# A two-layer decoder on eight cores: the quantiser's one-off weight steps and the bias columns moved to later pipeline steps, small vector work moved to other engines

**Profile.** The page is one execution under the profiler, slowest core; times in us unless marked ns, Lnnn a source line. Parts: engine busy times, 40 slices in busy tenths (PEclk is TensorE's granted clock), DMA queues, the critical chain, the costliest instruction groups (busy, mean ns, idle before and its releaser), DMA issues.

```text
span 263.5 us, 8571 instructions; the slowest of 8 cores (257.1 to 263.5 us)
## 1 busy us (share of the span) xinstructions
PE 226.6 (86%) x3620; PEld 169.6 (64%) x3620; DVE 165.9 (63%) x445; ACT 128.5 (49%) x249; POOL 117.8 (45%) x142
## 2 busy tenths in 40 slices
PE   6678897989859987999969999969979989788882
PEld 4335585877647865777768777757967766566431
DVE  4306698547997689558876762748467733955534
ACT  2344673556543656359526444434645724854042
POOL 6277886556862878378555321020364002620100
PEclk9765997789985899579979999986999999999998
DMA  6999700000000000000000000000000000000000
GB/s 125 308 320 335 273 7 4 0 5 2 2 2 0 6 2 2 0 5 1 2 2 4 5 2 2 2 0 4 0 1 2 4 0 2 0 2 0 2 0 20
DMA packets 1622, 9.63 MB, mean 37 GB/s; under 512 B 176, under 2 KB 560, under 8 KB 1072
## 3 DMA queue, kind: packets, MB, share of 16 engines
q1 hardware_dynamic: 1584, 9.08, 11.2%
HBM read 8.95 MB, written 0.13 MB: 34 GB/s over the span
## 4 chain that ended last, share of the span: by engine, by line
PE 53%; DVE 26%; issue 11%; ACT 5%; DMA 3%; POOL 1%; POOLq 0%; SPq 0%; DVEq 0%; ACTq 0%
DVE maxes L1442 8%; PE psS L1624 8%; PE psO L1688 7%; PE psT L1641 4%; DMA x<-x_tiles 3%; PE psK L1599 3%; PE psS L1037 2%; PE psK L1600 2%; PE psT L1634 2%; PE psV L1611 2%; PE psK L333 2%; PE psV L1707 2%; PE psS L590 2%; DVE maxes L1454 2%; PE psQ L1734 2%
## 5 line engine op out<-in xcount | busy, mean ns | idle before, releaser
L1442 DVE TENSOR_REDUCE maxes<-psS 128x16 f32<-128x1024 f32 x32 | 39.1, 1221 | 24.9 <-PE psS L1624 24.9
L1624 PE MATMUL psS<-kx,qT 32*64 32x256 f32 x512 | 42.7, 455 | 5.1 <-DVE maxes L1442 5.1
L1866 POOL TENSOR_TENSOR kx<-kT,w_A 128x1024 f32<-128x1024 f32 x16 | 31.4, 1961 | 26.9 <-ACT kT L1793 26.9
L1641 PE MATMUL psT<-qx,kT 32*64 32x256 f32 x512 | 38.9, 425 | 0.0
L1872 POOL TENSOR_TENSOR qx<-qT,w_A 128x1024 f32<-128x1024 f32 x16 | 32.9, 2059 | 6.2 <-PE psT L1641 6.2
L1801 ACT ACTIVATE probs<-psT 128x1024 f32<-128x1024 f32 x16 | 16.4, 1025 | 23.6 <-PE psT L1641 23.6
L1801 ACT ACTIVATE shifted<-psT 128x1024 f32<-128x1024 f32 x16 | 16.4, 1025 | 23.5 <-PE psT L1641 23.4
L1624 PEld LDWEIGHTS psS<-kx,qT 32*64 32x64 f32 x512 | 21.6, 155 | 8.9 <-issue 7.1
L1688 PEld LDWEIGHTS psO<-vbd,shifted 128*64 128x64 f32 x512 | 17.8, 149 | 6.2 <-issue 6.2
L1688 PEld LDWEIGHTS psO<-vbd,probs 128*64 128x64 f32 x512 | 17.0, 143 | 6.0 <-issue 6.0
L1397 ACT ACTIVATE xn<-x,in_shift,in_rstd 128x128 f32<-128x128 f32 x32 | 13.9, 485 | 13.4 <-POOL in_shift L1390 8.1
(11 more groups left out here) (320 smaller groups left out, 486.6 us busy)
## 6 DMA issues: line engine op xcount, KB each, us to landing
w_D<-weights_D SPq DMA_DIRECT2D x1, 2608.0 KB, 26.4
w_F<-weights_F SPq DMA_DIRECT2D x1, 1536.0 KB, 12.8
w_C<-weights_C SPq DMA_DIRECT2D x1, 1256.0 KB, 18.8
context<-ctx_T SPq DMA_DIRECT2D x1, 1024.0 KB, 16.4
x<-x_tiles SPq DMA_DIRECT2D x1, 896.0 KB, 8.7
w_E<-weights_E SPq DMA_DIRECT2D x1, 637.5 KB, 27.2
w_A<-weights_A SPq DMA_DIRECT2D x1, 330.0 KB, 6.4
w_B<-weights_B SPq DMA_DIRECT2D x1, 321.5 KB, 13.7
```

The source lines that it names most:

```text
L1442: nc.vector.tensor_reduce(maxes[:, k % 2, 2 * half:2 * half + 2, 0:2 * HG], psSS[:, :].rearrange("p (g r m) -> p g r m", g=2, m=S), AX.X, ...
L1624: last = nc.tensor.matmul(psS[g % 2][o:o + 64, n * 256:n * 256 + 256], qT4[rows_of(g), k % 4, batch(b)], kx2[rows_of(g), k % 2, :, batch(b ...
L1641: last = nc.tensor.matmul(psT[g % 2][64 * e:64 * e + 64, n * 256:n * 256 + 256], kT4[rows_of(g), k % 4, batch(2 * e + n)], qx2[rows_of(g), ...
L1866: nc.gpsimd.tensor_tensor(kx2[:, k % 2, :, :], bc(kT4[:, k % 4, :], 1, HG), bc(w("headmask"), 2, TOK), ALU.mult).then_inc(t.kx.sem, 1)
```

**Timings so far.**

| | us |
|---|---|
| time, median of three runs | 268.6 (265.49 to 277.44) |
| profiled execution | 265.38, span of its slowest core 263.5 |
| busy: TensorE (PE) | 226.6 (86%) |
| busy: VectorE (DVE) | 165.9 (63%) |
| busy: ScalarE (ACT) | 128.5 (49%) |
| busy: GpSimd (POOL) | 117.8 (45%) |
| mean granted TensorE clock of that core | 0.893 |

**Task.**

```python
# x: (32, 64, 128) float32, ctx: (32, 64, 128)
x = x + L0_attn(layernorm(x))             # 16 heads of 8, all 32 sequences
x = x + L0_xattn(layernorm(x), ctx, ctx)  # 16 heads, 4 key/value heads
x = x + L0_ffn(layernorm(x))              # 8 experts, top 2; the routing statistics need all 2048 tokens
x = x + L1_attn(layernorm(x))             # causal, with a bias per head on k, q and v
x = x + L1_xattn(layernorm(x), ctx, ctx)  # temperature from a small network
x = x + L1_ffn(layernorm(x))              # quantised linear, depthwise convolution over the sequence, silu, quantised linear

def _layernorm(x, eps=1e-5):              # L0_attn normalises once more inside, with gamma and beta
    m = mean(x); v = var(x)
    return (x - m) / sqrt(v + eps)

def weight_quant(w):                      # L1_ffn, for w1 and w2: does not depend on x
    scale = 1.0 / clip(mean(abs(w)), 1e-5)
    return clip(round(w * scale), -1, 1) / scale
```

**Modification.** The kernel after differs in four ways. The quantiser's steps go from steps 2 to 9 to later ones: the sums to step 11, the mean to step 12, the steps on w1 to step 13, those on w2 to step 14; the bias columns go from step 12 to step 15, and the tiny product that spreads the sums over the partitions to TensorE's step 12. The taps (1536 elements per partition) are computed by GpSimd after the last pipeline step, and the experts' selection matrix is copied by ScalarE. The epsilon of every layer norm in the pipeline is added by ScalarE, between the statistics of VectorE and the power of GpSimd, but for the last three of the router's. In items 0 to 7 the normalised heads are written over their sums in PSUM and added to x from there, so that TensorE's next values wait for the residual.

```diff
@@ -139,6 +139,7 @@
         minus_one = sb("minus_one", [P, 2, 1])
+        guards = sb("guards", [P, 2])
@@ -979,15 +980,15 @@
-        def taps_dve(dve):
-
-            nc.vector.tensor_tensor(taps[:], w("F_cw").rearrange("p (k f) -> p k f", k=3), bc(w("F_w1"), 1, 3), ALU.mult).then_inc(f.weights.sem, 1)
+        def taps_pool(pool):
+
+            pool.wait_ge(f.wstep.sem, f.wstep.at(5))
+            nc.gpsimd.tensor_tensor(taps[:], w("F_cw").rearrange("p (k f) -> p k f", k=3), bc(w("F_w1"), 1, 3), ALU.mult).then_inc(f.weights.sem, 1)
             nc.tensor.matmul(psV[:, 2 * P - 2:2 * P], ones[:], wsum[:], start=True, stop=True).then_inc(f.wsum_ps.sem, 1)
-            pe.wait_ge(f.wstep.sem, f.wstep.at(1))
@@ -1338,7 +1339,7 @@
-        cn = sems("route", "stats aggr vareps rstd shift normed xT_ps")
+        cn = sems("route", "stats aggr vareps late rstd shift normed xT_ps")
         c = sems("C", "xT logits_ps logits gate_ps gate gate_up silu hidden chosen sig route tally total_ps wd masks selmat sel_ps "
@@ -1347,6 +1348,7 @@
         STEPS = range(-3, ITEMS + 5)
+        LATE = ITEMS - 3
@@ -1364,7 +1366,7 @@
-        def pipe_norm_stats(dve, n, j, src, b, older, twice=False):
+        def pipe_norm_stats(dve, n, j, src, b, older):
@@ -1374,11 +1376,14 @@
                 nc.vector.bn_aggr(b.mv[:, a, :], b.stats[:, a, :]).then_inc(n.aggr.sem, 1)
-            dve.wait_ge(n.aggr.sem, n.aggr.at(2 * j + 2))
-            if twice:
-                nc.vector.tensor_scalar(b.vareps[:], b.mv[:, :, 1:2], 1.0 + EPS, EPS * EPS, ALU.mult, ALU.add).then_inc(n.vareps.sem, 1)
-            else:
-                nc.vector.tensor_scalar(b.vareps[:], b.mv[:, :, 1:2], EPS, None, ALU.add).then_inc(n.vareps.sem, 1)
+
+        def pipe_norm_variance(act, n, j, b, twice=False):
+
+            if j == 0:
+                act.wait_ge(init.half.sem, init.half.at(4))
+            act.wait_ge(n.aggr.sem, n.aggr.at(2 * j + 2))
+            nc.scalar.activation(b.vareps[:], b.mv[:, :, 1:2], ACT.Identity, bias=guards[:, int(twice):int(twice) + 1],
+                                 scale=1.0 + EPS if twice else 1.0).then_inc(n.vareps.sem, 1)
@@ -1402,7 +1407,11 @@
                 dve.wait_ge(load.x.sem, load.x.at(16))
-            pipe_norm_stats(dve, norm_in, k, tile_of(x, k % PAIRS), inorm[k % 2], k - 1, twice=not second(k))
+            pipe_norm_stats(dve, norm_in, k, tile_of(x, k % PAIRS), inorm[k % 2], k - 1)
+
+        def pipe_variance(act, k):
+
+            pipe_norm_variance(act, norm_in, k, inorm[k % 2], twice=not second(k))
@@ -1417,7 +1426,20 @@
             wait(dve, c.logits, j - 1)
-            pipe_norm_stats(dve, cn, j, tile_of(x, j), named({**cnorm._asdict(), "vareps": routevar[:, j % 2, :, :]}), min(j, 1))
+            pipe_norm_stats(dve, cn, j, tile_of(x, j), cnorm, min(j, 1))
+            if late(k):
+                dve.wait_ge(cn.aggr.sem, cn.aggr.at(2 * j + 2))
+                nc.vector.tensor_scalar(routevar[:, j % 2, :, :], cnorm.mv[:, :, 1:2], EPS, None, ALU.add).then_inc(cn.late.sem, 1)
+
+        def pipe_route_variance(act, k):
+
+            j = k - PAIRS
+            wait(act, cn.rstd, j)
+            pipe_norm_variance(act, cn, j, named({**cnorm._asdict(), "vareps": routevar[:, j % 2, :, :]}))
+
+        def late(k):
+
+            return k >= LATE
@@ -1425,7 +1447,10 @@
             else:
-                pool.wait_ge(cn.vareps.sem, cn.vareps.at(j + 1))
+                if late(k):
+                    pool.wait_ge(cn.late.sem, cn.late.at(k - LATE + 1))
+                else:
+                    pool.wait_ge(cn.vareps.sem, cn.vareps.at(j + 1))
                 wait(pool, c.logits, j - 1)
@@ -1469,8 +1494,8 @@
                 wait(dve, t.headsT_ps, k - PAIRS)
-            nc.vector.tensor_tensor(heads[:].rearrange("p a (h d) -> p a h d", d=DH), summed[:, :, :, 0:DH], bc(rsum[:], 3, DH),
-                                    ALU.mult).then_inc(t.heads.sem, 1)
+            to = heads[:].rearrange("p a (h d) -> p a h d", d=DH) if second(k) else summed[:, :, :, 0:DH]
+            nc.vector.tensor_tensor(to, summed[:, :, :, 0:DH], bc(rsum[:], 3, DH), ALU.mult).then_inc(t.heads.sem, 1)
@@ -1480,8 +1505,11 @@
                 wait(dve, t.heads, k + 1)
-                add = heads[:]
-            nc.vector.tensor_tensor(pair(x, k % PAIRS), add, pair(x, k % PAIRS), ALU.add).then_inc(t.res.sem, 1)
+                add = summed[:, :, :, 0:DH]
+            to = pair(x, k % PAIRS)
+            if not second(k):
+                to = to.rearrange("p t (h d) -> p t h d", d=DH)
+            nc.vector.tensor_tensor(to, add, to, ALU.add).then_inc(t.res.sem, 1)
@@ -1527,9 +1555,6 @@
                 dve_constants(dve)
-            if i == PAIRS:
-                dve.wait_ge(loads["C"].sem, loads["C"].at(16))
-                nc.vector.tensor_copy(selmat[:], w("C_sel", E8)).then_inc(c.selmat.sem, 1)
             if there(i - 1):
@@ -1553,6 +1578,8 @@
                 pipe_max_split(dve, i)
+            if i == ITEMS - 4:
+                weights_mean_dve(dve)
             if there(i - 2):
@@ -1561,16 +1588,16 @@
                 pipe_route_stats(dve, i - 3)
-            if i == 2:
+            if i == ITEMS - 5:
                 dve.wait_ge(loads["F"].sem, loads["F"].at(16))
                 weight_sums_dve(dve)
-            if i == 4:
-                weights_mean_dve(dve)
-            if 5 <= i < 9:
-                weights_dve(dve, i - 5)
-            if i == 9:
-                taps_dve(dve)
-            if i == PAIRS + 4:
+            if i == ITEMS - 3:
+                weights_dve(dve, 0)
+                weights_dve(dve, 1)
+            if i == ITEMS - 2:
+                weights_dve(dve, 2)
+                weights_dve(dve, 3)
+            if i == ITEMS - 1:
                 dve_bias_columns(dve)
@@ -1604,8 +1631,8 @@
                 wait(pe, t.res, k - 2)
-            if k == 4:
-                weights_pe(pe)
+            if k == ITEMS - 4:
+                pe.wait_ge(f.wstep.sem, f.wstep.at(1))
             p = weights_of(k)
@@ -1679,7 +1706,7 @@
                 wait(pe, t.v, 2 * k + 2)
-                wait(pe, t.heads, k)
+                wait(pe, t.heads if second(k - 1) else t.res, k)
             ring = probsTring[k % 2]
@@ -1695,6 +1722,8 @@
             wait(pe, t.res, k)
+            if k + 3 == ITEMS - 4:
+                weights_pe(pe)
             for a in range(2):
@@ -1837,6 +1866,8 @@
                 pipe_xT(act, i + 2)
+            if there(i + 3):
+                pipe_variance(act, i + 3)
             if there(i - 1):
@@ -1845,8 +1876,13 @@
                 pipe_v(act, i)
+            if routed(i - 3) and not late(i - 3):
+                pipe_route_variance(act, i - 3)
             if i - 3 == PAIRS:
                 own_route_apply(act)
+            if i == PAIRS:
+                act.wait_ge(loads["C"].sem, loads["C"].at(16))
+                nc.scalar.activation(selmat[:], w("C_sel", E8), ACT.Copy).then_inc(c.selmat.sem, 1)
             if i == ITEMS + 1:
@@ -1938,12 +1974,15 @@
             nc.gpsimd.memset(minus_one[:], -1.0).then_inc(init.half.sem, 1)
+            nc.gpsimd.memset(guards[:, 0:1], EPS).then_inc(init.half.sem, 1)
+            nc.gpsimd.memset(guards[:, 1:2], EPS * EPS).then_inc(init.half.sem, 1)
             nc.gpsimd.memset(minus_round[:], -ROUND).then_inc(init.round.sem, 1)
                 pipe_pool(pool, i)
+            taps_pool(pool)
             pool_masked(pool)
             pool.wait_ge(loads["E"].sem, loads["E"].at(16))
```

**Outcome.** Change in run time: -7.2%.

The changed kernel took 248.2 us (median of 4 runs, 248.18 to 248.29) beside 268.31 us of the kernel before in the same comparison: a ratio of 0.928, 95% interval 0.921 to 0.936, faster. The ratio leaves out one execution of the kernel before, of 277.44 us, which fell in a slower state that executions of any kernel on all eight cores sometimes show. The profiled execution took 248.29 us, its slowest core (core 3) 246.5 us.

The account below looks back on a forecast made before the run. A step ends with the later of TensorE and VectorE; TensorE sets undisturbed steps. With 14.1 us removed and 8.0 to 8.5 added, about 6 us less, 7 with early relief: 261.5 us, range 255 to 268.

Parts of the forecast that it names:

- The mechanism: At the end of a pipeline step, a long VectorE operation holds back the next maximum and so TensorE; a slow stretch follows.
- the early relief: Some relief in the early steps, claimed to take the gain from about 6 us to 7 us.
- the length of an undisturbed step: Pipeline steps without a one-off: 7.4 to 8.0 us, counted at about 7.8 us each.
- six steps: Item 5 to item 11: 54.9 us before, 46.8 us at about 7.8 us each, so 8.1 us removed.
- the early ones: The sums at step 2, moved away: worth about 1.5 us more.
- what the moved operations cost at their new place: Steps 13 and 14 together add 7 us, the bias columns at step 15 add 1 us.
- a stall of 4 us: At step 13, 6.2 us of added VectorE work stalls some 4 us, with a slow stretch of 2 us.
- 1 us for the bias columns: At step 15 they add 1 us, as about 5 us of TensorE work following them does not need the next maximum.
- step 12: Without the bias columns it falls from 12.6 us to about 8.1 us, so 4.5 us removed.
- its rival: 13 steps each wait 0.7 us behind ScalarE's queue, steps 13 and 14 stall 10 us: about 275 us; slower by over 2% 0.07.
- The PSUM operand and the epsilon as small change: VectorE loses 0.2 to 0.35 us a step by them; little shows, as TensorE sets undisturbed steps.

**Why the prediction was wrong, and in what it was right.**

The prediction was 261.5 us (255 to 268), faster by about 7 us. Measured were 248.2 us against 268.3, so the direction was right and the forecast gain was about a third of the measured one.

**The mechanism was right, and it is the main cause of the result.** One-off VectorE work at the end of a pipeline step holds back the next row maximum and TensorE with it, and the clock falls after the stall. TensorE's waits on VectorE in the first half went from 9.1 us (4.7, 3.6 and 0.8) to none, and the granted clock from 35 to 115 us of the slowest core from 0.81 to 0.91. With the one-off work alone put back at its old places the kernel took 262.9 us, within 1.1% of the kernel before (ratio 0.989, 0.977 to 1.002), and its eight steps from item 3 to item 11 took 68.0 us against 52.5. The move out of steps 2 to 9 is thus the main cause: these eight steps gave 16.5 us in the median of the cores, whose whole span fell by 18.8 us (260.0 to 241.2).

Between the two slowest cores, the forecast and the measurement compare like this (us; the step from item 11 to 12 changed by 0.1):

| part | forecast | measured |
|---|---|---|
| start to item 11 | 9.6 less, with the early relief about 10.6 | 21.1 less |
| item 12 to 13 | 4.5 less | 2.3 more |
| items 13 to 15 | 7 more | 0.6 more |
| item 15 to the end | 1 more | 1.2 more |
| whole span | 7 less | 17.0 less |

The second and third errors, 6.8 and 6.4 us, have opposite signs and nearly cancel, by luck. What is left is the first. (The measured times differ by 20.1 us and not by 17.0, since the median execution of the kernel before took 268.3 us and the profiled one 265.4.)

**Wrong: the length of an undisturbed step.** The prediction took it as 7.8 us, from the shortest steps of the kernel before, and got 8.1 us for six steps plus 1.5 us for the early ones. The steps without a one-off beside them take 6.44 us in the changed kernel, with TensorE busy for the whole of it at a clock of 1.00. Eight steps at 1.36 us less each are 10.9 us, the missing part. The shortest steps before were not undisturbed ones, as the stretches of the kernel before from item to item show (core 1, items 5 to 11; window, length, busy time of TensorE with its matmuls, of its weight loads, VectorE, ScalarE and GpSimd; granted clock; DMA):

```profile
59.90:67.88 7.98, 7.98 (x209) 6.44 (x205) 7.07 (x16) 5.92 (x10) 5.98 (x7) 0.99 0.01 2
67.88:77.65 9.77, 6.86 (x172) 5.30 (x171) 9.00 (x18) 5.11 (x10) 7.45 (x7) 0.98 0.01 3
77.65:87.78 10.13, 9.41 (x139) 7.00 (x139) 6.30 (x19) 3.43 (x7) 3.63 (x5) 0.52 0.01 2
87.78:95.59 7.81, 7.81 (x209) 6.37 (x205) 6.99 (x15) 5.74 (x10) 6.07 (x7) 1.00 0.01 3
95.59:104.54 8.95, 6.86 (x172) 5.30 (x171) 8.25 (x16) 5.10 (x10) 7.08 (x7) 1.00 0.02 4
104.54:114.81 10.27, 9.55 (x137) 6.98 (x137) 4.64 (x15) 3.42 (x7) 5.33 (x6) 0.50 0.01 2
```

The two shortest hold 209 matmuls each, and the one before the second of them only 139: it looks as if they take in work that a disturbed step left over. An average step holds 173, as the steps of the changed kernel do (173 and 177). Busy time times clock, summed over the six, is about 39.0 us, so 6.5 us a step. This estimate, from the trace of before alone, is within 0.1 us of what the changed kernel shows. Two other short steps, 7.38 and 7.70 us from items 11 and 14, lie where the router's work has begun, and they take 7.27 and 7.94 us in the changed kernel too. On three other cores of the same trace the step from item 10 to 11, which has no one-off, took 6.48 to 6.60 us (176 matmuls in 6.53 us at a clock of 1.00 on core 3).

**Wrong: what the moved operations cost at their new place.** The prediction carried the durations of before along: 0.16, 1.92, 2.12 and 2.00 us at step 13, a stall of 4 us and 7 us in all, and 1 us for the bias columns. They took 0.49, 0.43 and 0.49 us, and items 13 to 15 grew by 0.6 us. These durations are not a property of the operation. In every step GpSimd builds masked copies of the keys and the queries, here called masks, 1.89 us each. In the trace of before, the 2.12 us operation started at 73.32, while a GpSimd mask ran from 73.06 to 75.16, and ended at 75.44; the same kind of operation at 84.68, with no mask beside it, took 0.43 us:

```profile
73.06 2.10 POOL L1866 TENSOR_TENSOR kx<-kT,w_A 128x1024 f32<-128x1024 f32 x1 [1.19 <-ACT kT L1793]
84.68 0.43 DVE L978 TENSOR_SCALAR w_F<-w_F 128x512 f32<-128x512 f32 x1
```

So a VectorE operation of this kind that starts while such a mask runs ends shortly after it, here by 0.28 us. The page "SBUF — State Buffer" of the Trainium skill, in "Who interferes with whom", says that a VectorE instruction in a two-port mode contends with GpSimd, where whoever issues first gets the shared ports for the whole instruction and the other blocks, and that a VectorE instruction with two SBUF inputs contends with a GpSimd instruction that reads SBUF. The traces agree: the quantiser's operation took 2.12 us against 0.43 us, the residual with two SBUF inputs 2.12 us against 0.43 us, and the residual with one input in PSUM 0.43 us beside the same mask.

**Wrong: step 12.** With the bias columns gone it was to fall from 12.6 to 8.1 us; it rose to 15.0. The epsilon of the router's first norm went to the end of ScalarE's step and lay 3.6 us in its queue. On core 3 TensorE stood for 0.8 us waiting for that norm and for 0.7 us for the heads that ScalarE copies behind it (busy 3.49 of 5 us), and its granted clock was 0.50 for the next 10 us. With this one epsilon back on VectorE the step took 9.1 us and the kernel 243.3 us, so without this wait the forecast of 8.1 us would have been 1 us off. The prediction named waits behind ScalarE's queue as its rival, but spread over 13 steps at 0.7 us; it was one step at 6 us, and the other steps paid nothing.

**Wrong: the PSUM operand and the epsilon as small change.** The prediction said that little of them would show, since TensorE sets undisturbed steps. With the heads in SBUF again the kernel took 251.4 us: in the tight rhythm the residual starts just after the key mask does, takes about 2 us in place of 0.43 in most items, and items 3 to 11 take 57.3 us in place of 52.5. With the epsilon on VectorE again it took 260.6 us, but not by the epsilon's own time, since the first half stayed at 52.5 us. ScalarE's late variance holds GpSimd's masks back until the quantiser of step 13 is over (on core 4 it ends at 120.84 us and the first mask starts at 121.41). Without that delay the two met: 1.93 and 2.00 us, a stall of 2.5 us, and on four of eight cores a granted clock of 0.50 for about 45 us. The same kernel with the quantiser at steps 16 and 17, where no masks are built, had neither the stall nor the long stretch in its trace and took 243.2 us. And the move alone, without either of the small edits, gained nothing (265.2 us, ratio 1.005, 0.998 to 1.012), though its first half was 14 us shorter; the same stall came at step 13, and two of its eight cores paid the gain back at the low clock. So the forecast also failed in treating the parts as terms to be added. The 248.2 us needs the move and a timing that the epsilon's place supplies by chance.

Open: why the same stall of 2.5 us was followed by the low clock for about 45 us on four cores, 27 us on one, 14 us on two and 3.4 us on one. No run here varies that by itself.

**What to carry to other kernels.**

Before a VectorE operation is priced for a new place, look in the trace at what GpSimd does beside it: durations well above those of a sister operation of the same shape (2.12 us beside 0.43) belong to the meeting, not to the operation, and go away or come back with the timing. Take the undisturbed length of a pipeline step from the busy time of the engine that bounds it, weighted by its granted clock and averaged over several steps (6.5 us here, 6.44 measured), not from the shortest step that a disturbed pipeline shows (7.8 us). Put one-off work where GpSimd is idle, and judge a change on all eight cores, since one long low-clock stretch on one core is the time.

**What the runs showed that was not expected.**

- The clock can stay at 0.50 for some 45 us while TensorE is busy without a gap. It followed one stall of 2.5 us, in the changed kernel with all epsilons on VectorE; cores 2, 3, 4 and 6 of that execution had it and took 257 us, while core 1, with the same stall, took 239.5 us.
- An operation on 16 elements per partition is held as long as one on 512: the small product of the bias columns took 1.86 us before, ending with the mask beside it (134.75 and 134.71 us), and 0.17 us after.
- In these traces the one that starts first is the one that is not held. A mask takes 1.89 us alone, and also when a quantiser operation starts 0.25 us after it (113.90 and 114.15 us, with all epsilons on VectorE). Masks that began while a VectorE operation with SBUF operands was at work took 2.07 to 2.33 us (the latter in the kernel before, beside the bias columns).
